# Gathering a graph convolution's rows by block of 128 edges instead of by work item

### Which function is being tuned?

```python
def gcn_conv(x, src, dst, W, b):
    h = x @ W
    deg = segment_sum(ones, dst, num_segments=N) + 1.0
    dinv = rsqrt(deg)
    norm = dinv[src] * dinv[dst]
    agg = segment_sum(h[src] * norm[:, None], dst, num_segments=N)
    agg = agg + h * (dinv * dinv)[:, None]
    return agg + b

h = relu(gcn_conv(x, src, dst, W1, b1))     # 256 -> 128 features
h = relu(gcn_conv(h, src, dst, W2, b2))     # 128 -> 64 features
```

### What was edited?

Rows are gathered once per block: 98 steps of eight blocks (BSTEPS) in place of 104 steps of eight items. They go into a ring of 48 slots (RB), and each item's matmul takes the slot of its block from a list that TensorE loads into registers (`slot_of`). TensorE waits for the number of block steps that an item step needs (`need_of`), which GpSimd counts up (`landed`) in the middle of the next step. GpSimd waits, through a register, until the items of the slots' former blocks are summed (`free_of`). `prepare_edges` makes these lists and a transposed list of sources by block (`src_col`). The attention passes keep `gather_rows`' form by item.

```diff
+BSTEPS = -(-KT // (2 * HALF)) * 2
+RB = 6 * HALF
...
+        wrap, past = st.sb("wrap", [17, 1]), st.sb("past", [17, NIP])
+        slot_f, need_i, need_f = st.sb("slot_f", [1, NIP]), st.sb("need_i", [1, STEPS], I32), st.sb("need_f", [1, STEPS])
+        last_i, last_t = st.sb("last_i", [1, BSTEPS], I32), st.sb("last_t", [1, BSTEPS])
+        ringed = st.sem("ringed")
...
+                sp.dma_start(last_i[:, 6:BSTEPS],
+                             bass.AP(dst.tensor, dst.offset + HALF * P - 1, [[0, 1], [HALF * P, BSTEPS - 6], [1, 1]]))\
+                    .then_inc(loaded, 16)
+                sp.wait_ge(loaded, 16 * (n + 1))
...
-                for c in range(2 * KC):
+                for c in range(3 * KC):
                     dve.wait_ge(turned, c + 1)
-                    t = (hi_t, lo_t)[c // KC]
+                    t = (hi_t, lo_t, net.src_col)[c // KC]
                     dve.tensor_copy(t[:, c % KC * P:(c % KC + 1) * P], bank[c % 8][:, 0:P]).then_inc(copied, 1)
-                dve.wait_ge(copied, 2 * KC)
+                dve.wait_ge(copied, 3 * KC)
...
+                ch.link(dve.tensor_scalar(wrap[:], net.part[0:17, 0:1], 1.0, float(RB), ALU.add, ALU.mult))
+                dve.tensor_scalar(past[:], k_all[0:17, :], wrap[:], None, ALU.is_ge).then_inc(root, 1)
...
+                ch.link(dve.tensor_copy(need_i[:], k_all[0:1, HALF - 1::HALF]))
+                ch.mark(dve.tensor_scalar(need_i[:], need_i[:], 3, None, ALU.arith_shift_right))
+                ch.link(dve.tensor_scalar(last_i[:], last_i[:], 7, None, ALU.arith_shift_right))
+                ch.mark(dve.tensor_copy(need_f[:], need_i[:]))
+                ch.link(dve.tensor_copy(last_t[:], last_i[:]))
+                ch.mark(dve.tensor_scalar(net.need_of[:], need_f[:], 1.0, None, ALU.add))
+                ch.link(dve.scalar_tensor_tensor(out=last_t[:], in0=iota_i[0:1, 0:BSTEPS], scalar=float(HALF),
+                                                 in1=last_t[:], op0=ALU.mult, op1=ALU.add))
+                ch.mark(dve.tensor_scalar(net.free_of[:], last_t[:], float(HALF - RB), 1.0, ALU.add, ALU.max))
+                dve.wait_ge(ringed, 1)
+                for s in range(2):
+                    ch.link(dve.scalar_tensor_tensor(out=slot_f[:, s * IC:(s + 1) * IC], in0=bank[6 + s][0:1, 0:IC],
+                                                     scalar=-float(RB), in1=k_all[0:1, s * IC:(s + 1) * IC],
+                                                     op0=ALU.mult, op1=ALU.add))
+                ch.link(dve.tensor_copy(net.slot_of[:], slot_f[:]))
...
-                for c in range(2 * KC):
+                for c in range(3 * KC):
                     if c >= 8:
                         pe.wait_ge(copied, c - 7)
-                    pe.transpose(bank[c % 8][:, 0:P], (hi_f, lo_f)[c // KC][:, c % KC, :], net.ident[:])\
+                    pe.transpose(bank[c % 8][:, 0:P], (hi_f, lo_f, src_f)[c // KC][:, c % KC, :], net.ident[:])\
                         .then_inc(turned, 1)
...
+                pe.wait_ge(root, 6)
+                for s in range(2):
+                    mm = pe.matmul(bank[6 + s][0:1, 0:IC], net.ones[0:17, 0:1], past[:, s * IC:(s + 1) * IC],
+                                   start=True, stop=True)
+                mm.then_inc(ringed, 1)
...
+def gather_blocks(pool, net, table, slots, index, gathered, indexed, go, landed, freed):
+
+
+
+    def row(s, j):
+        pool.indirect_dma_start(slots[:, s * HALF + j, :], None, table,
+                                bass.IndirectOffsetOnAxis(ap=index[:, s, j:j + 1], axis=0)).then_inc(gathered[s], 16)
+
+    def step(q, s, turn, first=False):
+        if not first:
+            pool.wait_ge(freed, pool.value_load(net.free_of[0:1, bass.ds(q, 1)], min_val=1, max_val=NIP))
+            pool.sem_inc(go, 1)
+        pool.wait_ge(indexed, q + 1)
+        pool.sem_inc(go, 1)
+        for j in range(HALF // 2):
+            row(s, j)
+        if not (first and s == 0):
+            pool.wait_ge(gathered[(s - 1) % 6], (turn if s else turn - 1) * P + P)
+            pool.sem_inc(landed, 1)
+        for j in range(HALF // 2, HALF):
+            row(s, j)
+
+    for s in range(6):
+        step(s, s, 0, first=True)
+    with pool.Fori(1, BSTEPS // 6) as i:
+        for s in range(6):
+            step(i * 6 + s, s, i)
+    for s in range(2):
+        step(BSTEPS - 2 + s, s, BSTEPS // 6)
+    pool.wait_ge(gathered[1], (BSTEPS // 6) * P + P)
+    pool.sem_inc(landed, 1)
+
+
...
-        index = st.sb("index", [P, DEPTH, HALF], I32)
-        rows, onehot = st.sb("rows", [P, DEPTH, HALF, width]), st.sb("onehot", [P, DEPTH, HALF, P])
+        index = st.sb("index", [P, 6, HALF], I32)
+        rows, onehot = st.sb("rows", [P, RB, width]), st.sb("onehot", [P, DEPTH, HALF, P])
         sums = st.banks(4, "sum")
-        gathered = [st.sem(f"gathered{h}") for h in range(DEPTH)]
+        gathered = [st.sem(f"gathered{h}") for h in range(6)]
+        landed, reached = st.sem("landed"), st.sem("reached")
         indexed, go, summed, added, begun = (st.sem(x) for x in ("indexed", "go", "summed", "added", "begun"))
...
-                gather_rows(pool, table, rows, net.src_of, index, gathered, indexed, go, summed,
-                            lambda q: (q - DEPTH + 1) * HALF, own_index=False)
+                gather_blocks(pool, net, table, rows, index, gathered, indexed, go, landed, summed)
...
-                    index_step(act, net.src_of, index, gathered, indexed, q, h, turn)
-
-                for h in range(DEPTH):
+                    index_step(act, net.src_col, index, gathered, indexed, q, h, turn)
+
+                for h in range(6):
                     number(h, h, 0)
-                if make:
+                if not make:
+                    with act.Fori(1, BSTEPS // 6) as i:
+                        for h in range(6):
+                            number(i * 6 + h, h, i)
+                    for h in range(2):
+                        number(BSTEPS - 2 + h, h, BSTEPS // 6)
+                else:
                     for s in range(DEPTH):
                         copy_turned(s, s, 0)
-                with act.Fori(1, turns) as i:
-                    for h in range(DEPTH):
-                        q = i * DEPTH + h
-                        number(q, h, i)
-                        if make:
-                            copy_turned(q, h, i)
+                    with act.Fori(0, 7) as i:
+                        for k in range(12):
+                            number(i * 12 + 6 + k, k % 6, i * 2 + 1 + k // 6)
+                            copy_turned(i * 12 + 4 + k, k % DEPTH, i * 3 + 1 + k // DEPTH)
+                    for q in range(90, BSTEPS):
+                        number(q, q % 6, q // 6)
+                        copy_turned(q - 2, (q - 2) % DEPTH, (q - 2) // DEPTH)
+                    for q in range(BSTEPS - 2, STEPS):
+                        copy_turned(q, q % DEPTH, q // DEPTH)
...
+                slot = [pe.alloc_register(f"{name}_s{j}") for j in range(HALF)]
+                flat_rows = rows[:].rearrange("p n w -> p (n w)")
+
                 def sum_up(q, s, turn, fresh=False):
-                    pe.wait_ge(gathered[s], turn * P + P)
+                    pe.load(slot, net.slot_of[0:1, bass.ds(q * HALF, HALF)])
+                    pe.wait_ge(landed, pe.value_load(net.need_of[0:1, bass.ds(q, 1)], min_val=1, max_val=BSTEPS))
+                    pe.sem_inc(reached, 1)
                     if make:
                         pe.wait_ge(made, q + 1)
                     else:
@@ -696,7 +781,8 @@
                     for j in range(HALF):
                         if not (fresh and j < 4):
                             pe.wait_ge(added, q * HALF + j - 3)
-                        pe.matmul(sums[j % 4][:, 0:width], onehot[:, s, j, :], rows[:, s, j, :],
+                        at = pe.snap(slot[j], min_val=0, max_val=RB - 1) * width
+                        pe.matmul(sums[j % 4][:, 0:width], onehot[:, s, j, :], flat_rows[:, bass.ds(at, width)],
                                   start=True, stop=True).then_inc(summed, 1)
```

More of the change, by code:

```diff
@@ L59 @@
 AX = mybir.AxisListType.X
+assert BSTEPS % 6 == 2 and BSTEPS * HALF <= KP and NIP - (NT - 1) <= BSTEPS * HALF and NIP <= 18 * RB
 assert NS * SUP == NIP and NS % RING == 1 and NIP % P == P // 2
@@ L226, in prepare_edges @@
         iota_i, begun = st.sb("iota_i", [P, NIP]), st.sb("begun", [NT, NIP])
-        item_f = st.sb("item_f", [P, KC, NIP])
+        item_f = net.x[:, 0:KC * NIP].rearrange("p (c n) -> p c n", c=KC)
         t_all, k_all = st.sb("t_all", [P, NIP]), st.sb("k_all", [P, NIP])
@@ L241, in _ @@
                           allow_small_or_imprecise_dtypes=True).then_inc(padded, 1)
-                for t, v in ((src_i, 0), (dst_i, PAD_DST), (prev_i, PAD_DST), (next_i, PAD_DST)):
+                for t, v in ((src_i, 0), (dst_i, PAD_DST), (prev_i, PAD_DST), (next_i, PAD_DST), (last_i, 0)):
                     pool.memset(t[:], v).then_inc(padded, 1)
```

(29 more changed lines are left out.)

### What does the profiler show before the change?

How to read it: one execution, slowest core, us unless ns; L and a number is a source line. 1 busy time by engine, 2 the same in 40 slices (tenths; PEclk the granted TensorE clock), 3 DMA queues, 4 the chain that set the end, 5 groups by cost and what they waited for, 6 DMA issues and landing times. The chain is left out here.

```text
span 7845.9 us, 105393 instructions
## 1 busy us (share of the span) xinstructions
PE 5030.0 (64%) x21871; PEld 3584.3 (46%) x21873; DVE 3963.9 (51%) x11254; ACT 1173.2 (15%) x3527; POOL 4408.9 (56%) x4638
## 2 busy tenths in 40 slices
PE   2454554433334896777774778775677774489996
PEld 2444444433333554444443444443444442477875
DVE  9533333211114214777776677777577776811012
ACT  5111111000000221000003000003000002222221
POOL 9277777577774002777771777772677773022221
PEclk9766666555556787777777777777778776599998
DMA  0334343222221003656663565563565664155656
GB/s 9 105 131 133 129 133 120 76 77 80 77 80 38 8 0 126 190 182 191 189 187 104 181 190 185 186 189 96 185 190 184 188 190 141 38 164 172 181 171 198
DMA packets 613008, 1058.18 MB, mean 135 GB/s; under 512 B 195797, under 2 KB 364956, under 8 KB 612764
## 3 DMA queue, kind: packets, MB, share of 16 engines
q1 hardware_dynamic: 422592, 605.82, 23.3%
q0 software_dynamic: 183808, 443.70, 19.9%
q10 hardware_dynamic: 6364, 6.40, 0.2%
HBM read 913.69 MB, written 140.93 MB: 134 GB/s over the span
## 5 line engine op out<-in xcount | busy, mean ns | idle before, releaser
L1493 POOL DMA_INDIRECT x<-gat_rows,gat_pass_index x2496 | 2375.7, 952 | 830.3 <-issue 726.9
L1905 PE MATMUL gat_pass_sum<-gat_pass_msg,gat_pass_onehot 128*128 128x264 f32 x4992 | 2050.5, 534 | 525.3 <-DVE gat_pass_msg L1563 351.6
L535 POOL DMA_INDIRECT gcn_pass_rows<-gcn_rows,gcn_pass_index x1664 | 1574.0, 946 | 651.0 <-issue 457.1
L1905 PEld LDWEIGHTS gat_pass_sum<-gat_pass_msg,gat_pass_onehot 128*128 128x128 f32 x4992 | 1020.6, 241 | 1157.5 <-DVE acc L1552 620.1
L699 PE MATMUL gcn_pass_sum<-gcn_pass_rows,gcn_pass_onehot 128*128 128x128 f32 (+1 forms) x3328 | 767.8, 425 | 1204.4 <-DMA gcn_pass_rows<-gcn_rows,gcn_pass_index 1204.4
L699 PEld LDWEIGHTS gcn_pass_sum<-gcn_pass_rows,gcn_pass_onehot 128*128 128x128 f32 x3328 | 722.2, 329 | 1251.7 <-issue 1138.6
L656 DVE TENSOR_TENSOR acc<-acc,gcn_pass_sum 128x128 f32 (+1 forms) x1664 | 423.5, 255 | 1540.2 <-PE gcn_pass_sum L699 1356.6
L1552 DVE TENSOR_TENSOR acc<-acc,gat_pass_sum 128x264 f32 x2496 | 1049.1, 420 | 185.0 <-issue 123.2
L1563 DVE TENSOR_TENSOR gat_pass_msg<-x,gat_pass_weight 128x512 f32<-128x512 f32 x1248 | 838.9, 672 | 61.9 <-issue 61.7
L2448 DVE TENSOR_SCALAR moe_xe<-moe_x,moe_scale,moe_shift 128x256 f32<-128x256 f32 x112 | 55.7, 539 | 794.9 <-DMA moe_w<-in_L_ffn_W_dram 784.3
L2395 POOL DMA_INDIRECT slot_rows<-moe_y,moe_target x112 | 110.1, 983 | 596.2 <-DVEq L2458 577.4
(11 more groups left out here) (394 smaller groups left out, 5604.0 us busy)
## 6 DMA issues: line engine op xcount, KB each, us to landing
gat_pass_onehot<-hot SPq DMA_DIRECT2D x156, 1024.0 KB
moe_w<-in_L_ffn_W_dram SPq DMA_DIRECT2D x112, 1024.0 KB
gat_pass_hot_t<-hot_t SPq DMA_DIRECT2D x156, 512.0 KB
hot<-gcn_pass_onehot SPq DMA_DIRECT2D x104, 512.0 KB, 3.4
gcn_pass_onehot<-hot SPq DMA_DIRECT2D x104, 512.0 KB
x<-gat_rows,gat_pass_index POOLq DMA_INDIRECT x2496
gcn_pass_rows<-gcn_rows,gcn_pass_index POOLq DMA_INDIRECT x1664
hot_t<-gcn_pass_turned_sb SPq DMA_DIRECT2D x104, 256.0 KB, 2.1
```

Of the source, the lines that this page charges most:

```text
L535: pool.indirect_dma_start(slots[:, h, j, :], None, table, bass.IndirectOffsetOnAxis(ap=index[:, h, j:j + 1], axis=0))\
L1493: pool.indirect_dma_start(rows[:, s // 2, s % 2 * HALF + j, :], None, table, bass.IndirectOffsetOnAxis(ap=index[:, s, j:j + 1], axis=0))\
L1905: pe.matmul(sums[k % 4][:, 0:MW], onehot[:, s, k, :], msg[:, (2 * s + k // HALF) % RING, k % HALF, :], start=True, stop=True).then_inc(sum ...
```

### How long did it take before?

| | |
|---|---|
| time, median of 3 runs | 7833.07 us (7832.13 to 7857.02) |
| profiled execution, its own time | 7848.53 us |
| profiled execution, span of the profile | 7845.9 us |
| busy: TensorE, VectorE, GpSimd, ScalarE | 5030.0, 3963.9, 4408.9, 1173.2 us |
| gathers of the convolution passes (L535) | 1664, busy 1574.0 us |
| matmuls of the convolution passes (L699) | 3328, busy 767.8 us |
| additions of the convolution passes (L656) | 1664, busy 423.5 us |

### Did it help?

New time over old: 0.9855, so faster.

| | before | after |
|---|---|---|
| time, median of 4 runs each | 7834.03 us | 7723.07 us (7719.89 to 7736.35) |
| ratio after to before | | 0.9855, 95% interval 0.9833 to 0.9877 |
| span of the profiled execution | 7845.9 us | 7734.6 us |
| from the span's start to the first gather | 321.85 us | 328.01 us |
| from there to the second pass's first gather | 1099.13 us | 1040.31 us |

The time fell by 111 us, and so did the span. All of it came from the two convolution passes: 58.8 us from the first, 58.9 us from the second; 6.2 us were given back before the first gather, and the 5377 us behind the passes did not move.

The account below looks back on a forecast made before the run. GpSimd issuing row gathers was taken to bound the convolution passes. From 7833 us, minus 120 for fewer gathers, plus 5 for register loads and 10 for edge preparation, came 7728 us, between 7700 and 7790.

Parts of the forecast that it names:

- the passes are bound by the issue of gathers: Both convolution passes: GpSimd issuing row gathers sets the pace, one per 1.25 us (0.95 us busy, 0.3 us issue), waiting for nobody.
- all of 2 x 48 x 1.25 = 120 us lies on the path: Both convolution passes: 48 gathers fewer in each save 120 us, all on the path that sets the end.
- TensorE and VectorE have room to do 104 item steps while GpSimd does 98: Convolution passes: TensorE's 3.8 us of matmuls and 1.9 us of turning leave room in a step of about 9.6 us.
- GpSimd's register load per step hides behind a running gather: GpSimd, wait on free slots: each load costs 0 to 0.1 us; 184 steps give some 5 us.
- The rival: GpSimd: each register load waits 1 us for the gather to drain, 184 us more, 7902 us; slower by over 0.3%: chance 0.05.
- such a load, if it did not hide, costs 0.29 us: GpSimd, per step: priced from TensorE's own load of eight registers at 0.29 us; 184 x 0.29 is 53 us.
- the wait for the landing in mid step is free: GpSimd, after four gathers of a step: costs nothing, as 5 us have gone and landing takes 2.3 us.
- the lists in edge preparation cost about 10 us: End of edge preparation: seven transposes with copies, one small DMA and thirteen small VectorE operations add about 10 us.
- The thirteen VectorE operations: End of edge preparation: small added operations, at 0.58 us each at most, within the about 10 us.

### Why was the prediction right, and where its terms missed?

The main cause, measured: GpSimd's gathers set the length of both convolution passes, one per 1.25 us, and the change has 48 fewer in each. With the 96 gathers put back and all else of the change kept, the time went from 7723.07 to 7848.43 us, 0.2% above the 7836.73 us that the kernel before took beside it; with 184 more left out it fell by another 225 us, to 7498.0 us.

The prediction was 7728 us; 7723.07 us was measured. Point by point:

- That the passes are bound by the issue of gathers, and that all of 2 x 48 x 1.25 = 120 us lies on the path: it does, but for 2.4 us. The gathers take 120.1 us less, and the passes got 58.8 and 58.9 us shorter, 117.7 together. Most of what is missing stands at the ends, which the sum left out. TensorE's last step of the first pass begins 3.9 us after the last gather's end, 3.1 us before (in the second pass 3.3 and 2.9 us); 0.45 us of it pass between GpSimd's count of the landing and TensorE's first matmul. Another 0.75 us go to GpSimd's drain of 5.29 us, which now ends the second pass. The pass of 128 features and that of 64 gain the same, so it is the number of gathers and not their bytes.
- That TensorE and VectorE have room to do 104 item steps while GpSimd does 98: they have. A step is 9.4 us (979.5 / 104), not the 9.6 us of the prediction. TensorE stands idle for 928 us waiting for GpSimd's count, and with seven gathers of eight it still stood idle for 733 us.
- That GpSimd's register load per step hides behind a running gather, at about 5 us in all: it hides, and costs 0 rather than 5 us. The interval between gathers is 1.251 us before and after. The load itself takes 0.29 us; it was over some 6 us before its step's first gather, as GpSimd's sequencer runs ahead of the gathers. The rival, 1 us per load with the gather drained first, did not come; by the prediction's own terms it would have given 7907 us (7728 - 5 + 184), not 7902.
- That such a load, if it did not hide, costs 0.29 us: this was read from an idle time on TensorE that was not a load: the load ahead of it began at 3488.3 us, and was over 0.9 us before that idle time began. TensorE's loads of eight registers in the attention passes have rows of their own, at twice that:

```profile
L1847 PEldq TENSOR_LOAD <-t_of x312: 587/592/785, 3087.4 to 6561.3; - x156
```

- That the wait for the landing in mid step is free, because four gathers take 5 us and a landing 2.3 us: it is free where it stands. GpSimd saw the landing 2.0 us (first pass) and 1.5 us (second) after the step's last row, and never less than 2.4 us before the fifth gather. The 2.3 us had been read from TensorE's start. Put ahead of the eight gathers the wait made the kernel 415 us slower, with GpSimd standing still 2.35 us per step, where 310 to 370 us more had been expected from TensorE's 2.3 and 1.5 us.
- That the lists in edge preparation cost about 10 us: they cost 4.9 us, and 6.2 us had passed by the first gather. The thirteen VectorE operations were all priced at 0.58 us, the time of a wider one in the trace before; nine of them took 0.13 to 0.24 us.

That the forecast came within 5 us is in part luck: the register load was put 5 us too high and the preparation 4 us, and the gain 2.4 us too high the other way, so that the errors cancelled in part.

A GpSimd row of a gather is not the gather's whole time. The row ends after 0.94 us. With the wait put ahead of the gathers GpSimd saw the landing 1.6 us after the row's end, and its next row began 2.35 us after it. The Trainium skill, Perfetto Trace Analysis, section "DMA Instruction — SWDGE (GPSIMD)", says that the profiled end of such a DMA is the moment when the last of GpSimd's processors has written its descriptors, not when the data have moved; the trace agrees in so far as the landing was seen those 1.6 us later.

### What carries over to other kernels?

Where an engine issues gathers back to back, count them: here the pass was their number times the interval, for rows of 512 B and of 256 B alike, and removing repeated ones (48 of 832) paid 117.7 of 120.1 us, with the engines behind it seen waiting. Bookkeeping on that engine, here a register load, a wait and counts, was free, as its sequencer ran ahead of the gathers and each condition was met by then. A wait for data just asked for belongs several gathers later: the same wait cost nothing behind four gathers, and 2 us a step in front of them. An idle time beside an instruction is not yet that instruction's price: look for its own row first.

### What did the runs show of the hardware that was not expected?

- One register load, one wait and two counts more per step did not change the 0.30 us between two gathers; the pace is 1.251 us with and without them. The load took 0.29 us on GpSimd's sequencer, some 6 us before its step's first gather; on TensorE a load of eight registers took 0.59 us.
- The interval is the same 1.25 us for rows of 512 B and of 256 B, and for gathers whose rows nobody reads.
- With the wait ahead of the gathers, GpSimd saw the landing 1.61 us after the last gather's row in the pass of 512 B rows and 1.55 us in the pass of 256 B rows, and its next row began 0.76 us later. In the kernel before, TensorE, waiting for such landings itself, began after 2.3 and 1.5 us; why it was later in the first pass was not tried.
- Once GpSimd had stood still for a landing, a gap of about 1.5 us between two gathers came once in some ten steps, 18 times in all; in the changed kernel, where it does not stand still, none shows. Why was not tried.
